# Mixture-of-experts stages of a fused kernel: three up-projection buffers, rings of six and a lag of three

## What was changed

1. Routed stage: the up projections use three PSUM buffers (the third is made of the two `PB` banks), the GELU results and their f16 parts three slots, and the loads and results rings of six. The down projection follows the up projection by three units instead of two. The output scaling moves from ACT to DVE as one instruction per unit, which takes the gate and `INV2` together, and the copy of destinations and the scaling of gates become one copy. `steps` loads the table's values one unit at a time instead of a batch per turn of the loop, and the loop has six units instead of four.
2. The table of units is made in 14 dependent DVE steps instead of 35, and after the eighth half group of the shared stage instead of ahead of the first.
3. Four of the sixteen shared up projections and their GELUs run inside the routing, two after each half.
4. Four buffers instead of two for the rows to be scattered; five of the eight groups of rows are written ahead of the shared stage.
5. Tokens are laid out so that a partition holds four consecutive tokens of a group: the pieces of the input, output and results transfers become 2,048, 2,048 and 4,096 bytes instead of 512, 512 and 1,024.

```diff
 
...
     with engine.Fori(0, loops) as i:
-        if table:
-            known = table(i * unroll + (first - most), unroll + most)
+        known = {}
         for k in range(unroll):
             for lag, part in parts:
                 c = (k - lag) % unroll
                 h = i + (first + k - lag - c) // unroll
-                part(h * unroll + c, h, c, *([known[k - lag + most]] if table else ()))
+                if table and k - lag not in known:
+                    known[k - lag] = table(i * unroll + (first + k - lag), 1)[0]
+                part(h * unroll + c, h, c, *([known[k - lag]] if table else ()))
     for s in range(first + loops * unroll, count + most):
         straight(s)
...
     NA = 2 * NG
...
         XR = quarters.bitcast(F16).rearrange("p (t n) -> p t n", t=NT)
-        XHL = carve([2 * TPG * ROW]).bitcast(F16).rearrange("p (r t c n) -> p r t c n", r=2, t=TPG, c=2)
...
         carved[0] = routing_at
-        XT2 = carve([4 * RU]).bitcast(F16).rearrange("p (u c t) -> p u c t", u=4, c=2)
-        TAIL = carve([4 * RS_TILES * (ROW - 2 * P) // 2]).bitcast(F16).rearrange("p (u r n) -> p u r n", u=4,
-                                                                                r=RS_TILES)
-        YT = carve([4, RS_TILES, D])
-        DST = sb("DST", [P, 4, RS_TILES], U32)
-        GI = sb("GI", [P, 4, RS_TILES])
+        XT2 = carve([RING * RU]).bitcast(F16).rearrange("p (u c t) -> p u c t", u=RING, c=2)
+        TAIL = carve([RING * RS_TILES * (ROW - 2 * P) // 2]).bitcast(F16).rearrange("p (u r n) -> p u r n", u=RING,
+                                                                                   r=RS_TILES)
+        YT = RR[:].rearrange("p k n -> p (k n)")[:, 0:RING * RU].rearrange("p (u r d) -> p u r d", u=RING, r=RS_TILES)
+        HH3 = HHF.rearrange("p r n -> p (r n)")[:, 0:3 * HB * RU].rearrange("p (u n) -> p u n", u=3)
+        HL3 = HLF.rearrange("p r n -> p (r n)")[:, 0:3 * HB * RU].rearrange("p (u n) -> p u n", u=3)
+        DG = sb("DG", [P, RING, RS_TILES, 2], U32)
         YG = RR
 
...
         PC = [ctx.enter_context(nc.psum_tensor(f"PC{i}", [P, 512], F32)) for i in range(2)]
+
+        def up_out(k, b):
+
+            if k % 3 == 2:
+                return PBk[b // 2][:, b % 2 * RU:(b % 2 + 1) * RU]
+            return PA[k % 3][:, b * RU:(b + 1) * RU]
+
+        def down_out(k):
+
...
+        CONSTS, SCALE_STEPS, TABLE_STEPS = 23, 10, 14
...
-        x_view = x_in.rearrange("b (t p) d -> p (b t) d", p=P)
-        out_view = out.rearrange("b (t p) d -> p (b t) d", p=P)
-        results_view = results[0:2 * TOK, :].rearrange("(t p k) d -> p t (k d)", p=P, k=2)
+        x_view = x_in.rearrange("b (p t) d -> p b t d", p=P)
+        out_view = out.rearrange("b (p t) d -> p b t d", p=P)
+        results_view = results[0:2 * TOK, :].rearrange("(g p n) d -> p g (n d)", p=P, n=2 * TPG)
...
+            grouped = X[:].rearrange("p (g t) d -> p g t d", t=TPG)
+            for half in range(2):
+                mine = slice(half * NG // 2, (half + 1) * NG // 2)
+                sp.dma_start(grouped[:, mine, :, :], x_view[:, mine, :, :]).then_inc(s["x_loaded"], 16)
...
-                for k in range(2):
-                    sp.wait_ge(scattered[k], 16 * NT * (layer + 1))
+                for k in range(4):
+                    sp.wait_ge(scattered[k], 16 * 2 * TPG * (NG // 4) * (layer + 1))
...
-                    wait(sp, s["rh_ready"], layer * UNITS + u - 3)
-                    wait(sp, s["dst_ready"], layer * UNITS + u - 3)
-                    wait(sp, s["gate_scaled"], layer * UNITS + u - 3)
+                    wait(sp, s["rh_ready"], layer * UNITS + u - RING + 1)
+                    wait(sp, s["dst_ready"], layer * UNITS + u - RING + 1)
...
-                steps(sp, UNITS, 4, [(0, load_rows)])
-
...
-                    sp.dma_start(YG[:, k, :].rearrange("p (t c) -> p t c", t=TPG),
-                                 results_view[:, bass.ds(g * TPG, TPG), :]).then_inc(yg_loaded[k], 16)
+                    sp.dma_start(YG[:, bass.ds(k, 1), :],
+                                 results_view[:, bass.ds(g, 1), :]).then_inc(yg_loaded[k], 16)
...
-                sp.dma_start(out_view[:, bass.ds(g * TPG, TPG), :],
-                             X[:, bass.ds(g * TPG, TPG), :]).then_inc(s["stored"], 16)
+                sp.dma_start(out_view[:, bass.ds(g, 1), :, :],
+                             grouped[:, bass.ds(g, 1), :, :]).then_inc(s["stored"], 16)
...
-            const(pool.iota(dest[:], pattern=[[2 * P, NT], [1, 2]], base=0, channel_multiplier=2))
+            const(pool.iota(dest[:], pattern=[[2 * GT, NG], [2, TPG], [1, 2]], base=0,
+                            channel_multiplier=2 * TPG))
...
-                def scatter(n, h, k):
-                    if k % 2:
-                        return
-                    slot = k // 2
-
-                    pool.wait_ge(s["rows_ready"], 4 * (layer * NG + 2 * h + k // 2 + 1))
+                def scatter(g, h, slot):
+
+                    pool.wait_ge(s["rows_ready"], 4 * (layer * NG + g + 1))
                     settle(pool, s["pool_passed"])
                     for t in range(TPG):
...
                 def store_results(u, h, k):
                     n = layer * UNITS + u
 
-                    pool.wait_ge(c_read[k % 2], read("C", f"routed{layer}", k % 2, 2 * h + k // 2))
-                    pool.wait_ge(s["dst_ready"], n + 1)
+                    pool.wait_ge(s["out_done"], n + 1)
                     settle(pool, s["pool_passed"])
                     for r in range(RS_TILES):
                         pool.indirect_dma_start(
-                            results, bass.IndirectOffsetOnAxis(ap=DST[:, k, r:r + 1], axis=0),
+                            results, bass.IndirectOffsetOnAxis(ap=DG[:, k, r, 0:1], axis=0),
                             YT[:, k, r, :], None).then_inc(result_stored[k], 16)
 
-                steps(pool, UNITS, 4, [(0, store_results)])
+                steps(pool, UNITS, RING, [(0, store_results)])
...
 
+                def shared_gelu(n, h, k, early=False):
+                    if isinstance(n, int) and n < EARLY and not early:
+                        return
+                    m = layer * NA + n
+                    act.wait_ge(s["h1_ready"], m + 1)
+                    wait(act, s["hl_ready"], m - 3)
+                    for b in range(2):
+                        col = E * HB + 2 * (k % 2) + b
+                        ins = act.activation(HF[:, k, b * GT:(b + 1) * GT], PA[k % 2][:, b * GT:(b + 1) * GT],
+                                             ACT.Gelu, scale=INV1, bias=B1T[:, col:col + 1])
+                    ins.then_inc(a_read[k % 2], 1)
...
                     act.wait_ge(s["gap_ready"], 2 * layer + half + 1)
                     tiles = slice(half * HT, (half + 1) * HT)
                     act.activation(TH[:, tiles], DD[:, tiles], ACT.Tanh, scale=0.5).then_inc(s["th_ready"], 1)
+                    for n in range(half * EARLY // 2, (half + 1) * EARLY // 2):
+                        shared_gelu(n, 0, n, early=True)
...
-                def shared_gelu(n, h, k):
-                    m = layer * NA + n
-                    act.wait_ge(s["h1_ready"], m + 1)
-                    wait(act, s["hl_ready"], m - 3)
-                    for b in range(2):
-                        col = E * HB + 2 * (k % 2) + b
-                        ins = act.activation(HF[:, k, b * GT:(b + 1) * GT], PA[k % 2][:, b * GT:(b + 1) * GT],
-                                             ACT.Gelu, scale=INV1, bias=B1T[:, col:col + 1])
-                    ins.then_inc(a_read[k % 2], 1)
-
-                wait(act, s["hl_ready"], layer * NA)
-                wait(act, s["rhl_ready"], layer * UNITS)
                 act.wait_ge(s["routed_out_ready"], 2 * (layer + 1))
                 steps(act, NA, 4, [(0, gates_slot), (0, shared_gelu), (1, turn_gates)])
...
                 def routed_gelu(u, h, k, b1_at):
                     m = layer * UNITS + u
                     act.wait_ge(s["rh_ready"], m + 1)
-                    wait(act, s["rhl_ready"], m - 3)
+                    wait(act, s["rhl_ready"], m - 2)
                     settle(act, s["act_passed"])
                     for b in range(HB):
-                        ins = act.activation(HF[:, k, b * RU:(b + 1) * RU], PA[k % 2][:, b * RU:(b + 1) * RU],
+                        ins = act.activation(HF[:, k % 3, b * RU:(b + 1) * RU], up_out(k, b),
                                              ACT.Gelu, scale=INV1, bias=B1T[:, bass.ds(b1_at + b, 1)])
-                    ins.then_inc(a_read[k % 2], 1)
-
-                def routed_out(u, h, k, _):
-                    m = layer * UNITS + u
-                    act.wait_ge(s["ro_ready"], m + 1)
-                    wait(act, result_stored[k], 16 * RS_TILES * (layer * (UNITS // 4) + h))
-                    act.wait_ge(s["gate_scaled"], m + 1)
-                    settle(act, s["act_passed"])
```

(176 more changed lines are left out.)

26 lines of the change are left out of this document (11 added, 15 removed).

## What the kernel has to compute

```python
def ffn(x, gate_w, gate_b, w1, b1, w2, b2, ws1, bs1, ws2, bs2):
    xf = x.reshape(-1, DIM)
    top_w, top_i = top_k(xf @ gate_w + gate_b, 2)
    gw = softmax(top_w)
    combine = (gw[:, :, None] * one_hot(top_i, E)).sum(axis=1)
    out = zeros_like(xf)
    for e in range(E):
        out += combine[:, e:e + 1] * (gelu(xf @ w1[e] + b1[e]) @ w2[e] + b2[e])
    return out + gelu(xf @ ws1 + bs1) @ ws2 + bs2

x = x + attn_a(layernorm(x), ...)
x = x + ffn(layernorm(x), ...)
x = x + attn_b(layernorm(x), ...)
x = x + ffn(layernorm(x), ...)
```

## Where the time went without the edit

| what | value |
|---|---|
| median of 3 runs | 887.43 us (886.85 to 892.44) |
| profiled execution, its own time | 884.47 us |
| profiled execution, span | 882.9 us |
| busy: PE / DVE / ACT / POOL | 561.4 / 568.5 / 428.1 / 385.9 us |
| mean granted TensorE clock | 0.839 of full speed |
| layer 0: first scatter of rows starts, last ends | 225.6 us, 317.4 us |
| layer 0: first routed GELU starts | 338.8 us |
| issue time of POOL ahead of each indirect DMA in a row of them | 0.30 us |
| 375 to 478 us (routed stage): DVE split waits for ACT's GELU | 34.8 us |
| same part: ACT's output scaling waits for the down projection | 27.5 us |
| same part: POOL's store waits for ACT's output scaling | 24.6 us |
| same part: PE weight loads ahead of up, of down, "issue" | 14.4 us, 10.1 us |
| same part: copy of a unit's destinations on DVE | 0.16 us |
| ACT's output scaling, one of 128 columns (160 in all) | 0.363 us |

### Its profile

How to read it: one execution, slowest core, us unless ns; L and a number is a source line. 1 busy time by engine, 2 the same in 40 slices (tenths; PEclk the granted TensorE clock), 3 DMA queues, 4 the chain that set the end, 5 groups by cost and what they waited for, 6 DMA issues and landing times.

```text
span 882.9 us, 18042 instructions
## 1 busy us (share of the span) xinstructions
PE 561.4 (64%) x5137; PEld 430.2 (49%) x5138; DVE 568.5 (64%) x1380; ACT 428.1 (48%) x861; POOL 385.9 (44%) x353
## 2 busy tenths in 40 slices
PE   0364634652239898887885078832488998878760
PEld 0121214642216567776775057732155677767650
DVE  2868737877784455666664757777846556666645
ACT  1463489843232244777665034442313447676740
POOL 2009801141677732666665000004777325666660
PEclk9997876795577799999998589955668999999995
DMA  8300000000126121333331500000121214333319
GB/s 250 99 0 0 0 0 1 0 1 1 35 70 121 47 45 38 74 76 79 74 75 45 190 0 1 1 1 28 56 90 51 46 31 80 73 79 73 75 45 288
DMA packets 99941, 51.61 MB, mean 58 GB/s; under 512 B 71437, under 2 KB 92090, under 8 KB 99898
## 3 DMA queue, kind: packets, MB, share of 16 engines
q1 hardware_dynamic: 90682, 32.05, 15.7%
q0 software_dynamic: 9216, 19.02, 6.9%
HBM read 16.25 MB, written 24.30 MB: 46 GB/s over the span
## 4 chain that ended last, share of the span: by engine, by line
PE 28%; DVE 20%; issue 17%; ACT 16%; POOL 11%; DMA 5%; ACTq 1%; SPq 0%; DVEq 0%; POOLq 0%
POOL routed_rows L527 10%; ACT SC L728 7%; DVE big L1418 4%; PE PC L973 3%; DVE big L1415 2%; PE PC L975 2%; PE PC L941 2%; PE PC L974 2%; PE PC L800 2%; PE PA L814 2%; DMA RR<-expert_results 2%; PE PC L937 2%; DVE big L1131 1%; DVE W1L L1123 1%; DMA routed_rows<-big,SLQ 1%
## 5 line engine op out<-in xcount | busy, mean ns | idle before, releaser
L540 POOL DMA_INDIRECT expert_results<-big,DST x160 | 175.3, 1096 | 158.2 <-ACT big L739 103.1
L527 POOL DMA_INDIRECT routed_rows<-big,SLQ x128 | 142.8, 1115 | 175.5 <-DVE SLQ L1322 138.3
L728 ACT ACTIVATE SC<-PA,B1T,scl 128x256 f32<-128x256 f32 x320 | 154.3, 574 | 19.3 <-PE PA L959 18.9
L973 PE MATMUL PC<-W2H,big 128*128 x640 | 120.0, 222 | 21.4 <-DVE big L1418 21.2
L1415 DVE TENSOR_SCALAR big<-SC,scl 128x1024 f16<-128x1024 f32 x80 | 62.6, 782 | 95.8 <-ACT SC L728 95.8
L974 PE MATMUL PC<-W2H,big 128*128 x640 | 119.3, 221 | 0.0
L975 PE MATMUL PC<-W2L,big 128*128 x640 | 118.9, 220 | 0.0
L957 PE MATMUL PA<-big,W1H 128*128 128x256 f16 x320 | 87.6, 274 | 30.5 <-issue 25.9
L1418 DVE SCALAR_TENSOR_TENSOR big<-SC,scl,big 128x1024 f16<-128x1024 f32 x80 | 102.8, 1285 | 2.8
L712 ACT ACTIVATE SC<-PA,B1T,scl 128x512 f32<-128x512 f32 x64 | 44.9, 773 | 103.7 <-PE PA L911 103.7
L739 ACT ACTIVATE big<-PC,GI 128x128 f32<-128x128 f32 x160 | 50.0, 363 | 87.2 <-PE PC L975 76.2
(11 more groups left out here) (223 smaller groups left out, 1282.6 us busy)
## 6 DMA issues: line engine op xcount, KB each, us to landing
RR<-expert_results SPq DMA_DIRECT2D x16, 512.0 KB, 4.6
routed_rows<-big SPq DMA_DIRECT2D x24, 130.0 KB, 3.2
expert_results<-big,DST POOLq DMA_INDIRECT x160
big<-in_L_ffn_w SPq DMA_DIRECT2D x1, 2048.0 KB, 8.6
routed_rows<-big,SLQ POOLq DMA_INDIRECT x128
out_x<-X SPq DMA_DIRECT2D x8, 256.0 KB, 4.5
big<-routed_rows SPq DMA_TRANSPOSE x80
big<-routed_rows SPq DMA_DIRECT2D x80, 2.0 KB
```

What stands on the lines that cost most here:

```text
L527: pool.indirect_dma_start(routed, bass.IndirectOffsetOnAxis(ap=SLQ[:, slot, t, c:c + 1], axis=0), XHL[:, slot, t, c, :].bitcast(I32), None ...
L540: pool.indirect_dma_start(results, bass.IndirectOffsetOnAxis(ap=DST[:, k, r:r + 1], axis=0), YT[:, k, r, :], None).then_inc(result_stored[ ...
L728: ins = act.activation(HF[:, k, b * RU:(b + 1) * RU], PA[k % 2][:, b * RU:(b + 1) * RU], ACT.Gelu, scale=INV1, bias=B1T[:, bass.ds(b1_at + ...
L973: pe.matmul(o, hh, W2H[:, at], start=(b == 0), stop=False)
```

## A guess before measuring

It took a ring of waits, no engine being full, to bound the routed stage, and PE, POOL and DVE about equally once opened. Gains 30 + 20 + 4 less 6 make 48 us: 839 us, between 808 and 872.

## Timing with the edit

The kernel now needs 6.1% less time.

The kernel takes 833.67 us (median of 4 runs, 828.92 to 837.94) against 887.14 us for the kernel before on the same chip (4 runs). The ratio is 0.939, with a 95% interval of 0.931 to 0.947: 53 us faster. The profiled execution took 828.92 us, the fastest of the four; its span is 826.8 us.

A forecast was written before the change was run, and what follows sets the result against it.

The forecast's parts named there:

- The ring of waits: Routed stage: DVE waits for the GELU, ACT for the down projection, POOL for ACT; opening this ring takes off 30 us.
- Time of a unit: Routed stage after the change: 3.2 us a unit forecast, including 0.4 us for register loads; 30 us off over 80 units.
- PE's own work: Routed stage, PE's matmuls per unit: 1.32 us up and 1.46 us down projection, 2.78 us together.
- The 0.4 us left for single register loads: Routed stage: allowance per unit for table values loaded singly, nine per six units on PE, instead of in batches.
- The forecast's time of a unit before: Routed stage before the change: 1037 matmuls in 103 us, 36 to a unit, taken as 3.58 us each.
- Loads that cost as much one by one as in a batch: Routed stage, way to slower: each single load costs PE 1.77 us, 5.4 us a unit, 1017 us; slower by over 1%: 0.08.
- Ahead of the routed stage: Shared stage: DVE freed from waiting for scattered rows and 21 table steps, four up projections during routing; 10 us per layer.
- Larger pieces of the transfers: Input, results and output transfers, the closing 23 us being 88% DMA: larger pieces save 4 us in all.
- Filling and draining: Routed stage of each layer: one more unit of lag to fill and drain gives 6 us back.

## Afterwards

### Why the prediction was right, and where its reasons were not

Forecast were 839 us and a range of 808 to 872; 833.67 us were measured. The sum held, partly because misses in it cancelled, and some reasons in it did not hold.

- **The main cause.** About half of the gain, 26 to 27 of 53 us, comes from the place of the output scaling in ACT's program. It stood ahead of the GELU of a newer unit, so that this GELU waited for the down projection of the unit two before. Down projection (1.4 us), scaling (0.62), GELU (1.93) and split (2.07) then make a chain of 6.0 us. With the handovers between the engines one pass took 7.0 us on average in the kernel before (6.7 to 7.6), and there is one pass per two units: 3.5 us a unit. With only the order of the two exchanged, the kernel before took 860.8 instead of 886.3 us, and its two stages from first to last routed GELU lost 28 of the 37 us that the whole change takes off them. With the scaling put back on ACT ahead of the GELU, the kernel after with a lag of two took 860.3 instead of 829.7 us, with all its buffers in place.
- **The ring of waits** was read correctly, but the prediction gave three remedies as one: a third up buffer, a lag of three and the scaling moved to DVE. Taking the scaling from its place ahead of the GELU is enough to open the chain. With the lag back at two and the scaling on DVE the kernel took 829.7 us, so the lag was spare. How much the third up buffer brings was not tried alone; without it, with rings of four, batch loads and the order exchanged a unit took 3.16 us, against 3.01 us, and what these four share in the last 0.15 us was not taken apart.
- **Time of a unit: 3.2 us forecast, 3.01 us measured.** PE was the limit, as forecast: it was busy for 96% of the middle of the stage, DVE for 84%. The mis-sized term is PE's own work, taken from one unit of the timeline as 2.78 us; its down projection of 1.46 us there had pauses in it. In the kernel after, one unit follows another after 2.65 us where nothing pauses (up projections start at 387.85 and 390.50 us). The 0.4 us left for single register loads was nearly right, since 3.01 - 2.65 = 0.36 us. The share of the loads in the gain is small: in batches again, the kernel after took 838.5 us; as single loads alone, the kernel before took 885.4, against 884.7 us. The forecast's time of a unit before, 3.58 us, was also off: its stretch of 375 to 478 us runs past the last up projection, and 360 to 440 us give 3.50 us. From there its 3.2 us would have given 24 us over 80 units, so the two misses partly cancelled: 30 us were forecast, and the stage from first to last GELU lost 37 us.
- **Loads that cost as much one by one as in a batch**, the forecast's way to slower, did not come about: of the nine single loads in six units five show no pause over 0.2 us and four one of 0.3 to 0.6 us; that of a batch of nine is 2.0 to 2.2 us.
- **Ahead of the routed stage: 20 us forecast, 23 us measured** (14.1 and 9.0). DVE's wait for free row buffers was the right cause: with two buffers again and the rows written at their old places, the first routed GELU came 13 to 14 us later in each layer, as late as before the change or later, and the kernel took 847.1 us. DVE's waits for scattered rows are 40.4 us in the kernel before, 16.5 us after and 51.6 us with two buffers again. The shorter table and the early up projections, which the prediction named beside it, bring nothing while that wait stands. The scatters still last 91 us (224.1 to 315.4 us), as forecast, and now they are the limit.
- **Larger pieces of the transfers: 4 us forecast, none measured at the end.** The stretch from the first addition of results to the end is 17.2 and 17.1 us. The share of the DMA engines in it fell from 1.03 to 0.89, but what they move is the same: 323 GB/s before, 319 after. At the start 1.5 us less was seen, but in the five profiled kernels with the new layout the first scatter began at 223.4 to 227.6 us and in the three with the old one at 224.7 to 232.8 us, so this is not a gain that can be told from noise. The Trainium skill's page "DMA: Bandwidth & Descriptors", section "Specifications", gives 512 bytes as the least piece for full rate; the old pieces had 512 and 1,024 bytes, and the two stretches, where larger ones moved no more GB/s, agree with it.
- **Filling and draining: 6 us forecast**, 4.8 us measured behind the last GELU of both layers. With the lag back at two 3.9 us of them went again.

### What to carry to other kernels

Before adding buffers or lag to a pipeline, read the program order on each engine: an instruction for an old unit that waits for a late result, placed ahead of one for a new unit whose inputs are ready, closes a chain. Three up buffers and rings of six did not open it here. Exchanging the two in one line is the first thing to try. When a stage feeds a serial engine such as the one that issues scatters, give it enough buffers that the producer hardly waits, and then look at what that producer also does for the rest of the kernel.

### What the runs showed of the hardware

PE can come out of a pause at half clock. In the kernel after, PE stands idle for 7.84 us before the first routed up projection, and that one starts at 320.27 us at half clock (windows of the kernel after: busy us and instructions of PE, PEld, DVE, ACT and POOL, then granted clock, DMA share, GB/s):

```profile
300.00:312.00 12.00, 12.00 (x127) 8.91 (x125) 5.49 (x6) 3.23 (x5) 9.25 (x10) 1.00 0.15 47
312.00:320.20 8.20, 0.43 (x3) 0.24 (x2) 0.75 (x1) 0.00 (x0) 2.74 (x3) 0.78 0.18 49
320.20:323.00 2.80, 2.73 (x12) 1.64 (x12) 0.17 (x1) 0.00 (x0) 0.00 (x0) 0.50 0.33 54
323.00:325.00 2.00, 0.50 (x6) 0.45 (x6) 0.00 (x0) 1.77 (x4) 0.00 (x0) 0.90 0.26 54
325.00:345.00 20.00, 18.13 (x208) 14.70 (x206) 16.24 (x25) 13.51 (x29) 9.05 (x8) 1.00 0.37 73
```

```profile
320.27 0.39 PE L971 MATMUL PA<-big,W1H 128*128 128x256 f16 x1 [7.84 <-DMA big<-routed_rows]
320.46 0.42 PE L972 MATMUL PA<-big,W1H 128*128 128x256 f16 x1
...
324.51 0.28 PE L971 MATMUL PA<-big,W1H 128*128 128x256 f16 x1 [1.50 <-DMA big<-routed_rows]
324.63 0.27 PE L972 MATMUL PA<-big,W1H 128*128 128x256 f16 x1
```

A granted clock of 0.50 is the 1.2 GHz level; PE was at 1.00, or 2.4 GHz, while it worked without a break up to 312 us. The 12 matmuls of the unit start 0.21 us apart at it and 0.11 us apart at 2.4 GHz, so the first unit's up projection took about 1.2 us longer. That this reached the end is not shown: PE then waited 1.50 us more for the rows of the second unit.

Where PE is the limit, it does cost. With the table's values loaded in batches again, PE paused for about 2.0 us once per six units, and behind four of the eight pauses in the two routed stages the granted clock fell to 0.50 for a short while. Six units behind such a fall took 19.7 us, and 18.2 to 18.3 us where the clock stayed up. The pauses of 1.3 to 1.9 us at the heads of four units in the kernel before were followed by no such fall.

The other surprise is the price of reading values into PE's registers. Behind a batch of nine PE stands for 2.0 to 2.2 us; behind four of nine single loads its weight loads stand for 0.3 to 0.6 us each. Six units took 18.0 to 18.2 us with single loads and 18.2 to 18.3 us with a batch, where the clock stayed up. So splitting the batch only turned one long pause into several short ones; what it saved, 3 to 4 us per layer, is mostly the time lost at the lower clock.
